# Turning a four-layer image network's results to pixels: transposes with the mean as a column, added on VectorE

### What is the reference?

```python
def _L3_conv_ref(x, ...):
    xn = layernorm(x, ln1_w, ln1_b)
    xs = jnp.roll(xn, shift=(-SHIFT, -SHIFT), axis=(1, 2))
    xw = <7x7 windows of xs>
    qkv = xw @ qkv_w + qkv_b                    # 6 heads of 16
    attn = softmax(q @ k.T * scale)
    o = (attn @ v) @ proj_w + proj_b
    x = shortcut + roll(<windows back to the image>(o), (SHIFT, SHIFT))
    h = gelu(layernorm(x, ln2_w, ln2_b) @ mlp_w1 + mlp_b1)     # 96 -> 384
    return x + (h @ mlp_w2 + mlp_b2)            # (B, H, W, C), channels last
```

### Which lines change?

- The 7 matmuls with `SUM` become 7 transposes of the 97 x 56 rows, each 97 columns wide in PSUM, so that the mean stands in column 97 of every image row; `SUM` and its two setup instructions go.
- ScalarE's two copies to `Y` go.
- VectorE gets a function `tokens`, run between `values_odd` and `over_sums`: two small copies of the mean columns from PSUM to the new tile `YM`, a wait for them (`y_means`), and two additions of PSUM and the broadcast mean into `Y`, which release `y`.

```diff
-            Y = sb("Y", [W, 2, WS, C]); SUM = sb("SUM", [C + 1, C])
+            Y = sb("Y", [W, 2, WS, C]); YM = sb("YM", [W, 2, WS, 1])
...
-                if kind == "L3":
-
-                    dve.tensor_copy(SUM[0:C], ident[0:C, 0:C])
-                    dve.memset(SUM[C:C + 1], 1.0)
...
-            names += ["yt", "y"]
+            names += ["yt", "y_means", "y"]
...
                     for k in rows:
-                        mm = pe.matmul(bank(TOKEN_BANK[k // 5])[0:W, (k % 5) * C:(k % 5 + 1) * C],
-                                       X2[:, st.v, k * W:(k + 1) * W], SUM[:], start=True, stop=True)
+                        mm = pe.transpose(bank(TOKEN_BANK[k // 5])[0:W, (k % 5) * (C + 1):(k % 5 + 1) * (C + 1)],
+                                          X2[:, st.v, k * W:(k + 1) * W], ident[0:C + 1, 0:C + 1])
...
-                    if st.n and kind == "L3":
-                        st.wait("yt", 3)
-
-                        st.wait_turn(stored[st.v], 5, N_STORES)
-                        act.copy(Y[:, st.v, 0:5, :].rearrange("c k n -> c (k n)"), bank(TOKEN_BANK[0])[0:W, 0:5 * C])
-                        act.copy(Y[:, st.v, 5:7, :].rearrange("c k n -> c (k n)"), bank(TOKEN_BANK[1])[0:W, 0:2 * C]).then_inc(s["y"], 1)
...
+                def tokens(st):
+
+                    st.wait("yt", 3)
+
+                    st.wait_turn(stored[st.v], 5, N_STORES)
+                    parts = [(rows, bank(bk)[0:W, 0:(rows.stop - rows.start) * (C + 1)].rearrange("c (k n) -> c k n", n=C + 1))
+                             for bk, rows in zip(TOKEN_BANK, (slice(0, 5), slice(5, 7)))]
+                    for rows, turned in parts:
+                        ins = dve.tensor_copy(YM[:, st.v, rows], turned[:, :, C:C + 1])
+                    ins.then_inc(s["y_means"], 1)
+                    st.wait("y_means", 3)
+                    for rows, turned in parts:
+                        ins = dve.tensor_tensor(Y[:, st.v, rows], turned[:, :, 0:C], YM[:, st.v, rows].broadcast_to([W, rows.stop - rows.start, C]), ALU.add)
+                    ins.then_inc(s["y"], 1)
...
                     if st.f:
                         values_odd(st)
+                    if st.n and kind == "L3":
+                        tokens(st)
                     if st.k:
                         over_sums(st)
```

### What does the profiler show before the change?

One profiled execution on the slowest core, in us unless ns is written; L12 is line 12 of the kernel. 1 busy time (PEld: TensorE's weight loads), 2 busy tenths in 40 slices (PEclk: granted clock), 3 DMA queues, 4 the chain that ended last, 5 costly groups with the idle time before them and its releaser, 6 DMA issues. The chain is left out here.

```text
span 11243.6 us, 395055 instructions
## 1 busy us (share of the span) xinstructions
PE 10697.9 (95%) x160084; PEld 8550.1 (76%) x160084; DVE 7313.1 (65%) x12431; ACT 7724.4 (69%) x13429; POOL 5856.8 (52%) x7492
## 2 busy tenths in 40 slices
PE   6999998999999999998989999998999999999999
PEld 4666666777777777777767777776888888888888
DVE  4555555777777777773467676766666666666666
ACT  4555554777777777774357676765777777777777
POOL 2333334777777777771034444443555555555555
PEclk9999998999999999999989999998999999999999
DMA  2111111222222222225633333332111111111110
GB/s 60 51 46 51 46 42 36 52 52 52 52 52 52 52 52 52 52 52 173 215 80 79 76 80 76 80 77 51 26 26 26 25 25 26 26 26 26 25 25 23
DMA packets 1105555, 617.35 MB, mean 55 GB/s; under 512 B 864635, under 2 KB 1076550, under 8 KB 1099688
## 3 DMA queue, kind: packets, MB, share of 16 engines
q1 hardware_dynamic: 1091368, 552.46, 20.4%
q10 hardware_dynamic: 12288, 38.54, 1.0%
HBM read 307.18 MB, written 282.75 MB: 52 GB/s over the span
## 5 line engine op out<-in xcount | busy, mean ns | idle before, releaser
L1501 POOL TENSOR_TENSOR L_HdL<-L_Hd,L_HdH 128x392 fp32r<-128x392 f32 x1536 | 1576.8, 1027 | 280.9 <-POOL L_HdH L1499 279.3
L1006 PE MATMUL banks<-L_ident,L_PR 113*113 113x113 f32 x9216 | 1201.7, 267 | 1.2 <-DVE L_X L1407 0.7
L1006 PEld LDWEIGHTS banks<-L_ident,L_PR 113*113 113x113 f32 x9216 | 1143.6, 180 | 67.2 <-DVE L_X L1407 9.8
L1235 ACT COPY L_PT<-banks 113x452 f32<-113x452 f32 x1792 | 886.1, 538 | 397.7 <-PE banks L1006 394.3
L1251 ACT ACTIVATE L_PR<-L_SX 113x588 f32<-113x588 f32 x1536 | 1088.5, 709 | 86.5 <-DVE L_SX L1379 10.2
L1069 PE MATMUL banks<-L_VB,L_PT 113*49 113x34 f32 x36864 | 1064.8, 213 | 2.0 <-ACT L_PT L1235 1.0
L1373 DVE TENSOR_REDUCE L_MX<-banks 113x12 f32<-113x588 f32 x1024 | 783.6, 765 | 433.5 <-PE banks L1052 433.5
L1069 PEld LDWEIGHTS banks<-L_VB,L_PT 113*49 113x49 f32 x36864 | 1016.7, 126 | 25.5 <-issue 1.8
L1490 POOL CAST L_XNH<-L_XN 97x392 fp32r<-97x392 f32 x512 | 448.6, 876 | 1105.4 <-DVE L_XN L1420 1105.4
L1499 POOL CAST L_HdH<-L_Hd 128x392 fp32r<-128x392 f32 x1536 | 784.6, 511 | 459.9 <-issue 425.6
L1052 PEld LDWEIGHTS banks<-L_KX,L_QT 32*49 32x49 f32 x36864 | 565.1, 119 | 333.9 <-issue 331.8
(11 more groups left out here) (249 smaller groups left out, 28455.0 us busy)
## 6 DMA issues: line engine op xcount, KB each, us to landing
L_X<-after_L SPq DMA_DIRECT2D x768, 147.0 KB
after_L<-L_X SPq DMA_DIRECT2D x512, 147.0 KB
conv_T<-L_norm_by_phase SPq DMA_DIRECT2D x96, 512.0 KB, 3.3
L_norm_by_phase<-L_XP SPq DMA_DIRECT2D x512, 84.0 KB, 2.1
scan_XT<-in_x SPq DMA_DIRECT2D x32, 1176.0 KB, 6.9
L_norm<-L_XA SPq DMA_DIRECT2D x256, 147.0 KB, 1.9
L_conv<-conv_D ACTq DMA_DIRECT2D x96, 392.0 KB, 3.0
L_XR<-L_norm SPq DMA_DIRECT2D x256, 147.0 KB, 2.4
```

What stands on the lines that cost most here:

```text
L1006: mm = pe.transpose(bank(TURN[a])[0:SPAN, (k % 4) * SPAN:(k % 4 + 1) * SPAN], PR[:, st.v if lag else st.u, 2 * k:2 * k + 2, :].rearrange(" ...
L1235: act.copy(PT[:, st.v if lag else st.u, 4 * a:4 * a + 4, :].rearrange("c k q -> c (k q)"), bank(TURN[a])[0:SPAN, 0:4 * SPAN]).then_inc(s[f ...
L1501: pool.tensor_tensor(HdL[:, u, j].bitcast(F32R), Hd[:, u, j], HdH[:, u, j], ALU.subtract).then_inc(s[f"hd_parts_{j}"], 1)
```

### How long did it take before?

| | |
|---|---|
| time, median of 3 | 11244.17 us (11234.27 to 11250.2) |
| the profiled execution, its time and span | 11245.42 us, 11243.6 us |
| TensorE busy | 95% |
| TensorE weight loads | 76% |
| ScalarE busy | 69% |
| VectorE busy | 65% |
| GpSimd busy | 52% |
| share of the span on the chain that ended last | TensorE 30%, all others 0% |

### Faster or slower?

New time over old: 0.9982, so close to no change.

The kernel took 11225.02 us (median of 17 runs, 11214.48 to 11232.96), against 11244.17 us before: ratio 0.9982, interval 0.9975 to 0.9988. That is faster by 0.18%, 19 us, about 0.075 us for each of L3's 256 steps. The forecast was 56 us.

What follows compares the result with a forecast made beforehand. TensorE sets L3's step, with a new wait for VectorE's `y`: 0.45 us freed, about 0.2 us of it idle, so 256 times 0.22 to 0.25 us is 56 to 64 us off: 11188 us, range 11135 to 11245.

Steps and rivals of the forecast that it cites:

- The changed kernel would be limited by VectorE's chain and not by TensorE: L3's second hidden matmul: waits for `y` from VectorE, starts about 0.25 us earlier; TensorE idle the other 0.2 us.
- The cost of VectorE's new pieces: VectorE's `tokens` in L3: additions of 0.66 and 0.36 us, mean copies of 0.16 us each.
- The forecast's strongest case for a slower kernel: VectorE in L3: small PSUM copies 0.31 us each, strided reads slower, `y` 0.1 us after 9514.23: 11270 us; slower 0.13.
- When the chain starts: VectorE in L3: `values_odd` begins at 9512.22, the following piece overlaps its end by about 0.08 us, `tokens` starts at 9512.71.
- the step that failed: L3's second hidden matmul: starting about 0.25 us earlier, it saves 0.22 to 0.25 us a step, 56 to 64 us.
- What the transposes save TensorE: TensorE's turning in L3: seven transposes about 0.7 us against 1.16, about 0.45 us a step, 115 us if nothing else held.
- ScalarE's freed 0.87 us would gain nothing: ScalarE in L3: losing 0.87 us of work brings the Gelus forward and gains nothing more.

### Why the prediction held in direction and was far too large

The main cause of the outcome: seven transposes in the place of seven fp32 matmuls give TensorE, which sets the length of L3's steps, 0.33 us a step, but most of it is lost again because TensorE then waits for VectorE, which was put in charge of releasing the PSUM bank that the second hidden matmul writes. With the transposes alone, and the copies left on ScalarE without the mean, the kernel took 11150.01 us beside 11236.17 of the kernel before, 86 us less; the changed kernel took 11225.02 us beside 11244.17, 19 us less. With VectorE's small copies and additions only moved ahead of its copy of the values, the changed kernel took 11145.58 us beside 11236.17: the whole gain was back.

Point by point:

- **The changed kernel would be limited by VectorE's chain and not by TensorE: right.** In the trace after, the weight load of the second hidden matmul stands idle for 0.29 us in each step (22.4 us over 76 steps) until VectorE's addition is done, and the matmul starts 0.13 us later behind the first one than before. Taking 0.26 us of work out of that chain (the copies of the mean) shortened the step by 0.23 us.
- **The cost of VectorE's new pieces: right.** 0.650 and 0.339 us for the additions and 0.155 and 0.141 us for the small copies, against 0.66, 0.36 and 0.16 forecast from VectorE's other work on PSUM. The forecast's strongest case for a slower kernel, small copies at 0.31 us each, did not come about.
- **When the chain starts: 0.1 us off.** The forecast let the first small copy start 0.49 us behind the start of the copy of the values, by the overlap that two key products have. It started 0.59 us behind (9512.53 and 9513.12), 0.03 us after that copy had ended. In no trace did VectorE's next piece overlap this copy, which works on the partitions from 64 on, where its neighbours start at partition 0: with the two plain copies to `Y` behind it in place of the four pieces, the first started 0.04 us after its end (9508.26 and 9508.30), and the second 0.08 us before the end of the first (9508.95 and 9508.87). The start partition is the difference that the code shows; no run varied it alone. The pieces behind it, overlapping and a little cheaper than forecast, made up half. From VectorE's addition that makes X2, with which its chain begins (start 9508.82 before, 9509.13 after), to the second hidden matmul, start to start, it took 5.41 us before (9508.82 to 9514.23) and 5.21 us after (9509.13 to 9514.34): 0.20 us won, where 0.25 was forecast.
- **What the wait costs TensorE: the step that failed.** The sum took it that everything behind the second hidden matmul would follow at the distances of before, so that an earlier start of 0.25 us was 0.25 us off the step. But the wait held the matmul's weight load too, and such a matmul does not start like one in a stream. Its first part took 0.45 us instead of 0.34, the next part started 0.29 us behind it instead of 0.17, and the scores started 0.74 us behind it instead of 0.63. From the second hidden matmul to the next step's making of X2 it now took 0.09 us more (12.96 less 5.21 is 7.75 us, 13.07 less 5.41 was 7.66). 0.20 less 0.09 is 0.11 us a step, 28 us over 256 steps, where the profiled spans differ by 23 and the medians by 19 us (0.01 us of rounding in a step is 2.6 us here). With the small copies taken out, and with them the gap, the step fell by 0.23 us, which is the gap of 0.13 and the slower start of 0.11 together, and the kernel took 11145.67 us.
- **What the transposes save TensorE: too large, without effect on this time.** 0.45 us a step was forecast by the spacing of other transposes. Their own time did fall by 0.45 (1.16 to 0.71), but they begin 0.09 to 0.10 us later behind the values, and the heads take 0.03 us more. The time with the transposes alone bears out 0.33 us: 256 times that is 84 us, 86 were measured.
- **ScalarE's freed 0.87 us would gain nothing: right.** With only the two copies moved to VectorE and the matmuls left as they were, the kernel took 11238.78 us beside 11236.17 of the kernel before, ratio 1.0004 (0.9994 to 1.0013).

The Trainium skill bears on the failed step. Its page "TensorE: Matmul & The Clock Gate", section "Step-by-step: what each phase is for", says that the drain of one matmul overlaps the filling of the next in a stream, and that an isolated matmul can't hide it. The trace has 340 ns in the stream and 445 ns behind the gap, and the granted clock was 0.99 of full speed, the upper level of 2.4 GHz, in this stretch both before and after, so it is not the clock. Whether the 105 ns are a drain isn't shown: the rows of the weight loads, in the last section, speak rather for a load that no other matmul covers. The same section says that matmuls stay in program order, so that one which waits holds all behind it; here the scores behind it started later with it.

### What carries over to other kernels?

Work given to another engine is free only if what it releases still comes ahead of the engine that sets the pace, measured against that engine's new, earlier time and not its old one. Where both chains are close, look first at the order of work on the receiving engine: the release belongs ahead of work that nobody is waiting for, and here that change of order was worth 66 us by the ratios and 79 by the medians (of two occasions), more than three times the change itself. And a stall in a stream of matmuls cost more here than its length: the 0.13 us by which the matmul was late, and 0.11 us behind it.

### What did the runs show of the hardware that was not expected?

- **A weight load that isn't ahead.** Held for 0.13 us beyond its ordinary distance, a matmul of 392 columns lasted 0.445 us instead of 0.340, and delayed what followed by 0.11 us. The mean of the first parts rose from 404 to 440 ns, and was back at 405 ns with the gap removed:

```profile
L1011 PE MATMUL banks<-L_XN2H,L_W1H 97*128 97x392 f32 x234 | 94.7, 405 | 0.0
```

  The long form needs no gap in front of it. In the kernel before, the first hidden matmul has it too (0.45 us at 9513.59, the next part 0.28 us behind), right behind the heads. What the long ones share is the weight load: it starts with the matmul (9513.59 and 9513.59 before, 9514.34 and 9514.34 after) or at most 0.03 us ahead, and not 0.18 us ahead (9514.05 and 9514.23). In L3 the kernel before has four such matmuls of 392 columns a step, and the changed kernel five. With 97 columns of weights in place of 128 the excess is smaller, 0.08 us, as in this one of the kernel before, from the second half of the MLP:

```profile
9507.99 0.16 PEld L1105 LDWEIGHTS banks<-L_HdH,L_W2H 128*97 128x97 f32 x1
9507.99 0.43 PE L1105 MATMUL banks<-L_HdH,L_W2H 128*97 128x392 f32 x1
...
9508.26 0.35 PE L1105 MATMUL banks<-L_HdL,L_W2H 128*97 128x392 f32 x1
```

  So the 0.11 us is, by these rows, the part of the weight load that no earlier matmul covers. No run changed the load alone.

- **Transposes behind small fp32 matmuls.** The first of the seven began 0.86 to 0.87 us after the start of the 32 value matmuls, where the matmul with `SUM` began after 0.76 to 0.77 us, in every kernel that had the transposes. Why wasn't tried.
- **A small copy that is late now and then.** With the additions ahead of the copy of the values, the second of the two small copies started 0.39 us behind the first in the step below, with 0.23 us of idle that has no releaser. This came in 10 of the 251 pairs from 7900 us on in that trace; in the others it started 0.08 us behind, as in the other order, where the two together take 0.22 us. It held nobody there, and what it is stays open.

```profile
9509.13 0.15 DVE L1398 COPY L_YM<-banks 56x5 f32<-56x5 f32 x1
9509.52 0.15 DVE L1398 COPY L_YM<-banks 56x2 f32<-56x2 f32 x1 [0.23 <-issue]
```
